# Issuing a small SBUF-to-SBUF transfer from ScalarE in place of SyncE, in a decoder layer

## The diff under test

ScalarE waits for its own copy into `shift` to be complete and then issues the two transfers itself, before it goes on to B.cq0. SyncE no longer waits for the copy and issues neither. The transfers, their semaphore and all other orders stay as they are.

```diff
@@ @block.sync
-            def shift_row(b):
-                wait(sp, "act_a", b, "mt")
-                for j in range(2):
-                    row = q_st[ROWS * j + R_MAX:ROWS * j + R_ALL].bitcast(F32)
-                    sp.dma_start(row, shift[H // 2 * j:H // 2 * j + H // 2].bitcast(F32)).then_inc(ld_shift, 16)
@@ the start
-            shift_row(0)
             sp.wait_ge(w_split, 3)
@@ def iteration(i, stages="XABC"):
                 if "C" in stages:
                     store(i - 1)
-                if "A" in stages:
-                    shift_row(i + 1)
                 if "B" in stages and "A" in stages:
                     load_c(i + 1, True)
@@ @block.scalar, stage A, step mt
                     nc.scalar.copy(shift[:], S[0:H, 0, 0:T]).then_inc(s, 1)
+                    wait(act, "act_a", b, "mt")
+                    for j in range(2):
+                        row = q_st[ROWS * j + R_MAX:ROWS * j + R_ALL].bitcast(F32)
+                        act.dma_start(row, shift[H // 2 * j:H // 2 * j + H // 2].bitcast(F32)).then_inc(ld_shift, 16)
                     if not again:
                         output_weights()
```

## The computation

```python
def _L0_attn_ref(x, Wq, Wk, Wv, Wo):
    q, k, v = (proj(Wq), proj(Wk), proj(Wv))             # 16 heads of 16
    scores = jnp.einsum('bhqd,bhkd->bhqk', q, k) * hd ** -0.5
    scores = scores + bias[None]                         # ALiBi
    scores = jnp.where(causal[None, None], scores, -jnp.inf)
    attn = jax.nn.softmax(scores, axis=-1)
    out = jnp.einsum('bhqk,bhkd->bhqd', attn, v)
    return out.transpose(0, 2, 1, 3).reshape(B, T, D) @ Wo.T
...
    x = _layernorm(x + _L0_attn_ref(x, ...))
    x = _layernorm(x + _L0_xattn_ref(x, ctx_768, ...))
    x = _layernorm(x + _L0_ffn_ref(x, ...))              # tanh(((x@w)@a1)@a2 + bias)
```

## Where the time went without the edit

| | before |
|---|---|
| median of 3 runs | 854.62 us |
| profiled execution: its time, its span | 854.37 us, 852.3 us |
| TensorE matmul, busy share of the span | 95% (813.0 us) |
| VectorE | 72% |
| ScalarE | 43% |
| GpSimd | 25% |
| share of TensorE in the chain that ended last | 84% |
| mean granted TensorE clock, as a share of full speed | 0.983 |

### One profiled run, no edit

One profiled execution on the slowest core, in us unless ns is written; L12 is line 12 of the kernel. 1 busy time (PEld: TensorE's weight loads), 2 busy tenths in 40 slices (PEclk: granted clock), 3 DMA queues, 4 the chain that ended last, 5 costly groups with the idle time before them and its releaser, 6 DMA issues.

```text
span 852.3 us, 24298 instructions
## 1 busy us (share of the span) xinstructions
PE 813.0 (95%) x9269; PEld 687.6 (81%) x9269; DVE 611.6 (72%) x1151; ACT 364.5 (43%) x588; POOL 213.5 (25%) x236
## 2 busy tenths in 40 slices
PE   6669999999999999999999999999999999999995
PEld 5458788887978788897878888887888879786874
DVE  2357686877868687786868777786868778686663
ACT  4334526344453625344362534445263444525240
POOL 2321230313223131322313032322303132221223
PEclk9789999999999999999999999999999999999998
DMA  5670403213040412304040320404031130400000
GB/s 169 210 233 15 145 16 108 66 35 126 25 145 25 123 35 74 97 13 145 25 145 12 98 73 19 140 25 145 12 120 50 40 118 25 134 26 12 2 14 12
DMA packets 64364, 65.16 MB, mean 76 GB/s; under 512 B 6982, under 2 KB 60390, under 8 KB 63974
## 3 DMA queue, kind: packets, MB, share of 16 engines
q1 hardware_dynamic: 64332, 64.71, 25.0%
HBM read 43.44 MB, written 20.97 MB: 76 GB/s over the span
## 4 chain that ended last, share of the span: by engine, by line
PE 84%; DVE 6%; ACT 2%; issue 2%; POOL 2%; SPq 1%; DMA 1%; DVEq 0%; POOLq 0%
PE ps_B L446 25%; PE ps_B L682 10%; PE ps_A L446 8%; PE ps_B L477 7%; PE ps_B L662 6%; PE ps_A L559 4%; PE ps_A L539 4%; PE ps_A L568 4%; PE ps_B L617 3%; PE ps_A L511 3%; PE ps_B L647 2%; PE ps_B L667 2%; PE ps_A L572 2%; ACT p_old L823 2%; POOL rs L1146 1%
## 5 line engine op out<-in xcount | busy, mean ns | idle before, releaser
L1176 POOL TENSOR_TENSOR cq_lo<-x,cq_hi 128x512 fp32r<-128x512 f32 x32 | 41.3, 1290 | 347.6 <-ACT cq_hi L866 347.6
L955 DVE TENSOR_REDUCE nmax<-ps_A 128x4 f32<-128x1024 f32 (+1 forms) x96 | 114.2, 1219 | 14.1 <-PE ps_A L511 12.9
L849 ACT COPY cv<-ps_B 120x512 f32<-120x512 f32 x32 | 18.8, 586 | 139.5 <-PE ps_B L617 139.5
L877 ACT ACTIVATE p_x<-ps_B 120x1024 f32<-120x1024 f32 x64 | 64.4, 1025 | 24.1 <-PE ps_B L667 23.7
L446 PE MATMUL ps_B<-x_hi,w_xq_hi 128*128 128x256 f32 x256 | 74.5, 291 | 0.1
L446 PE MATMUL ps_B<-w_xo_hi,cq_hi 128*128 128x256 f32 x256 | 73.6, 287 | 0.0
L1029 DVE TENSOR_REDUCE nmax_x<-ps_B 128x8 f32<-128x960 f32 x64 | 71.1, 1151 | 2.9 <-PE ps_B L647 2.7
L446 PE MATMUL ps_B<-w_xo_lo,cq_hi 128*128 128x256 f32 x256 | 71.9, 281 | 0.0
L446 PE MATMUL ps_B<-w_xo_hi,cq_lo 128*128 128x256 f32 x256 | 71.8, 281 | 0.0
L446 PE MATMUL ps_B<-x_hi,w_xq_lo 128*128 128x256 f32 x256 | 71.5, 279 | 0.0
L446 PE MATMUL ps_B<-x_lo,w_xq_hi 128*128 128x256 f32 x256 | 71.4, 279 | 0.0
(11 more groups left out here) (151 smaller groups left out, 2217.4 us busy)
## 6 DMA issues: line engine op xcount, KB each, us to landing
q_st<-scr_q SPq DMA_DIRECT2D x64, 128.0 KB, 2.4
k_st<-scr_k SPq DMA_DIRECT2D x64, 128.0 KB, 2.5
x_T<-in_xT SPq DMA_DIRECT2D x16, 256.0 KB, 3.2
scr_q<-q_hi SPq DMA_DIRECT2D x16, 256.0 KB, 3.3
scr_q<-q_lo SPq DMA_DIRECT2D x16, 256.0 KB, 3.5
scr_k<-k_hi SPq DMA_DIRECT2D x16, 256.0 KB, 3.6
scr_k<-k_lo SPq DMA_DIRECT2D x16, 256.0 KB, 3.8
q_st<-scr_q SPq DMA_DIRECT2D x64, 64.0 KB, 2.5
```

Of the source, the lines that this page charges most:

```text
L877: nc.scalar.activation(p_x[0:NK, n % 2].rearrange("p j c -> p (j c)"), S[0:NK].rearrange("p k c -> p (k c)"), ACT.Exp, scale=DX ** -0.5).t ...
L955: nc.vector.tensor_reduce(dst, src, AX.X, ALU.max, negate=True).then_inc(s, 1)
```

## Timing with the edit

The edit cost 4.3% of the run time.

The changed kernel takes 891.01 us (median; 889.27 to 894.81), the kernel before 854.95 us beside it. The ratio is 1.0431, 95% interval 1.0409 to 1.0453: 36 us or 4.3% slower, where 868.5 us was forecast.

What follows compares the result with a forecast made beforehand. TensorE, busy for 95% of the span, was taken as the bound. 15 waits of 1.0 us, less about 1 us of old waits, gave 854.6 + 14 = 868.6 us; predicted 868.5 us, range 857 to 873 us.

Steps and rivals of the forecast that it cites:

- The size of the wait: Ahead of B.n0: copies to cq_hi 1.45 us later, less 0.46 us slack, delay TensorE 1.0 us in each of 15 iterations.
- TensorE stands still for that long: Ahead of B.n0, TensorE idles for the 1.0 us by which B.n0 starts later, 15 us over 15 iterations.
- The other side: At ScalarE's issues: costing 0.2 us or less, they stay within 0.46 us of slack; up to 1.7 us saved, 853.5 us.

## Looking back

### Why the prediction was wrong

The prediction had the change slower, and it had one of the mechanisms: ScalarE held by its issues makes TensorE wait. But it forecast 868.5 us with a range up to 873 us, and the kernel took 891.0 us. Of the three costs that the runs show, two were not in it.

**The main cause: ScalarE stands in TensorE's way while it issues.** An issue takes 0.63 us of ScalarE's time, two take 1.31 us, and the copies of the cross-attention's queries queue behind them. The first score product of the cross-attention, B.n0, needs those copies, and in the steady iterations TensorE is idle for 1.22 us ahead of it. Where ScalarE did 1.66 us of copying that nothing needs in place of the issues, with every transfer left on SyncE, the kernel took 885.2 us against 854.4. That is 31 of the 36 us that the change cost. With only one of the two transfers issued by ScalarE it took 864.0 us, and TensorE waited 0.52 us each time. Everything lost in the iterations, the waits and the half clock behind them, hangs on this delay: the 14 iterations took 713.6 us with the needless copying and 713.7 us with the issues.

**The size of the wait came out right, in part by luck.** The prediction had the copies start 1.45 us later and gave B.n0 0.46 us of slack, so 1.0 us was lost in each of 15 iterations. Per iteration at full clock 0.98 us was lost (49.95 or so against 48.98 us), but neither term was right. ScalarE's delay was 1.61 us (1.88 less 0.27), as its next copy starts 0.18 us after the issues end. The slack was only some 0.3 us: B.n0 starts 0.13 us after the VectorE step that it needs has ended, and the sum left no time for that. Counted from the copy of the maxima, B.n0 thus started 1.30 us later (3.92 in place of 2.62 us). About 0.3 us of it came back in each iteration. The second score product of self-attention, A.s0, used to start 0.68 us after B.n0 and now starts 0.49 us after it, for the most part because its small wait for the transfers (0.16 us here, 1.7 us over the whole run) is gone; the prediction had put that at about 1 us for the run. Where the last 0.1 us came back was not traced.

**The step that failed: "TensorE stands still for that long", with nothing said to follow from it.** The prediction let a wait cost its own length and put the clock at nothing. After such a wait the granted clock fell from 1.00 to 0.50 for some 6.8 us, in five of the 14 iterations that the trace lets one measure, and each such iteration took 3 us more. Of TensorE's two levels, that is 2.4 and 1.2 GHz. With the wait filled by five spare matmuls, nothing else undone, the kernel took 874.9 us in place of 891.0, and the clock stayed at 1.00 in every iteration. So the clock cost 16 us by the medians, and 14.7 us over the 14 iterations of the profiled executions, more than the 13.7 us of the waits that brought it about. The Trainium skill, TensorE: Matmul & The Clock Gate, section "Part 1: The HAM clock gate", says that the gate has only a half and a full level and sets them by how busy TensorE has been; the stretches agree, with 0.50 and 1.00 wherever one does not straddle a change. Why the clock falls in five iterations and not in the other nine, whose waits look alike, stays open. The falls are regular, though: they came 102.4 or 153.6 us apart, after every second or third wait, and by the same distances where ScalarE did needless copying in place of the issues. Which wait is followed by a fall may thus depend on its moment and not on its length; no run tests that.

**The step that was missing: SyncE's wait had held the big loads back.** The prediction counted SyncE's part as a mere removal. At the start SyncE's wait for the first copy of the maxima stood ahead of eight loads. Without it they went out from 27.5 us on, ahead of the first sequence's two transfers, whose issue now came at 38.4 us. In the changed kernel's timelines of SyncE, ScalarE and TensorE:

```profile
27.54 1.09 SPq L395 DMA_DIRECT2D p_x<-in_xwv  x1
...
38.43 1.87 ACTq L801 DMA_DIRECT2D q_st<-shift  x2
...
45.61 0.80 PE L550 MATMUL ps_A<-q_st,k_st 51*128 51x256 f32 x4 [3.91 <-DMA q_st<-shift]
```

TensorE waited 3.9 us for them, and the start lost 5.4 us in all. The rest was not taken apart; TensorE's clock stood at 0.50 for some 34 of the first 84 us, against 20 before. The DMA engines were busy with the loads while the transfers were under way, as the stretch from 38 to 39 us shows, the kernel before first and then the changed one (the last two columns are the busy share of the DMA engines, which the profile can put above 1, and GB/s):

```profile
38.00:39.00 1.00, 1.00 (x4) 0.74 (x3) 0.00 (x0) 1.00 (x3) 1.00 (x2) 0.50 0.02 5
38.00:39.00 1.00, 1.00 (x4) 0.82 (x4) 0.00 (x0) 0.36 (x1) 1.00 (x2) 0.50 1.27 266
```

With the loads held until the transfers had landed, the second copy of the maxima was back at 78.72 us, its time before, from 84.11. With SyncE waiting for the copy of the maxima alone, the loads went out beside the transfers, TensorE still waited 2.8 us, and the second copy came at 85.51 us. In all runs it came at 78.7 to 79.2 us where the first transfers had gone out ahead of the loads, and at 83.9 to 85.5 us where they had not. The Trainium skill, DMA: Bandwidth & Descriptors, section "Issuing engines are not separate DMA queues", says that all issuers use the same 16 DMA engines. The run with the loads held agrees: the transfers on ScalarE's own queue were late only when SyncE's loads were under way.

**The sum.** 14 x 0.98 = 13.7 us of waits, 14.6 us of half clock, 5.4 us at the start and 1.6 us from the last copy of the maxima to the end, where the fifteenth wait lies, give 35.3 us, the difference of the two spans. The 14.6 us are what the 14 iterations took beyond those waits; with the gap filled the same 14 took 14.7 us less.

**The other side.** The prediction allowed that an issue might cost ScalarE 0.2 us or less, which would have given 853.5 us. That did not happen: an issue costs it 0.63 us. The Trainium skill, Perfetto Trace Analysis, section "DMA Instruction — HWDGE (DVE, Sync)", reads the recorded time of an issue as time of the issuing sequencer and not as movement of data. Here that is seen in ScalarE's next copy, which starts at 441.17 us, 0.18 us after the two issues end.

### What to carry to other kernels

A DMA issue is paid for by the engine that makes it, so it belongs on a queue with idle time at that moment, and its cost has to be set against the slack of the next step on that engine; a share of 43% busy over the whole span says nothing of that moment. When TensorE is the bound, price a new wait twice: its length, and the half clock that may follow it, here 3 us after about one in three of the waits of 1.2 us. Before taking a wait off a queue in order, look at what stands behind it, as the wait may be what keeps large loads away from a small transfer that is urgent.

### What the runs showed of the hardware

- With an idle gap of 1.2 us of TensorE in each iteration, the granted clock fell from 1.00 to 0.50 in 5 or 6 of 14 iterations, for some 6.8 us each time; in the one shown, TensorE had done 2.6 us of short matmuls since the gap. With gaps of 0.52 us it fell in 2 of 14. With no new gap, or with the gap filled, it fell in none.
- In the changed kernel these falls came 102.4 or 153.6 us apart.
- The first pair of issues on ScalarE took 1.87 us and a later pair 1.31 us; with the loads held back the first pair still took 1.86 us.
- TensorE waited 3.9 us for small transfers that went out behind large loads of another engine's queue, 2.8 us for them beside the loads, and not at all when the loads followed their landing.
